# The scan masks of a segment sum and maximum are read from PSUM copies, and GpSimd opens with 26 small scatters

## The diff under test

The mask chunk that a scan reads is first copied by VectorE from SBUF to PSUM. For phase 0 that is a 104-column copy for each chunk and kind into bank 7, each followed by a wait; for phase 1 it is four copies of 416 columns into banks 0 to 3, ahead of the chunks, whose loop is now unrolled. The other operands of the scans (`xs`, the carried column and the output in `sc`) stay in SBUF. GpSimd issues 26 indirect scatters of zeros into scratch DRAM tensors, with between 16 and 128 rows and 16 to 128 columns, after its addition to `xn` and before its first scatter of the sort, and waits for all of them.

```diff
--- before.py
+++ after.py
@@ -86,6 +86,10 @@
     scan_dram = [nc.dram_tensor(f"scanned_rows{h}", [ROWS + P + 2, 2 * F], f32, kind="Internal").ap()
                  for h in range(PH)]
 
+    trials = [128, 128, 128, 127, 127, 125, 125, 126, 124, 120, 120, 112, 112, 96, 64, 64, 32, 20, 16, 16]
+    wide = [128, 128, 64, 64, 16, 16]
+    trial_dram = [nc.dram_tensor(f"trial{n}", [P, F], f32, kind="Internal").ap() for n in range(len(trials))]
+    wide_dram = [nc.dram_tensor(f"wide{n}", [P, w], f32, kind="Internal").ap() for n, w in enumerate(wide)]
     ctx = ExitStack()
     with ctx:
         def sb(name, shape, dt):
@@ -199,6 +203,8 @@
         pN = banks[:, 7, 0:NT]
         pX = banks[:, 7, :].rearrange("p (k n) -> p k n", k=4)
         pF = banks[:, 4:8, :]
+        pM = [banks[:, 7, kind * CH:(kind + 1) * CH] for kind in range(2)]
+        HALF = NCH // 2 * CH
 
         s_const = sem("s_const")
         s_castc = sem("s_castc")
@@ -238,6 +244,8 @@
         s_xs = [sem(f"s_xs{b}") for b in range(2)]
         s_open = sem("s_open")
         s_half = sem("s_half")
+        s_mask = sem("s_mask")
+        s_probe = sem("s_probe")
         s_sc = sem("s_sc")
         s_so = [sem(f"s_so{b}") for b in range(2)]
         s_nf = sem("s_nf")
@@ -413,6 +421,14 @@
             nc.gpsimd.tensor_tensor(xn[:], xn[:], b2b[:].unsqueeze(1).to_broadcast([P, NT, D]),
                                     ALU.add).then_inc(s_xb, 1)
 
+            for n, rows in enumerate(trials):
+                g.indirect_dma_start(trial_dram[n], bass.IndirectOffsetOnAxis(prow[0:rows, 0:1], 0),
+                                     zeros[0:rows, 0:F], None).then_inc(s_probe, 16)
+            for n, w in enumerate(wide):
+                g.indirect_dma_start(wide_dram[n], bass.IndirectOffsetOnAxis(prow[:, 0:1], 0),
+                                     zeros[:, 0:w], None).then_inc(s_probe, 16)
+            g.wait_ge(s_probe, 16 * (len(trials) + len(wide)))
+
             def scatter(i, j, ph, tiles=K, parts=P):
                 g.wait_ge(s_feat[j], 16 * (i + 1))
                 g.wait_ge(s_pos, J * i + j + 1)
@@ -626,13 +642,17 @@
             keep_flat = keep[:].rearrange("p h r -> p (h r)")
             keepm_flat = keepm[:].rearrange("p h r -> p (h r)")
 
-            def scans(k, b, ph, kind, features):
-
-
-                rows = bass.ds(R * ph + k * CH, CH)
+            def chunk_mask(k, kind):
+
+                nc.vector.tensor_copy(pM[kind], (keep_flat, keepm_flat)[kind][:, bass.ds(k * CH, CH)]).then_inc(s_mask, 1)
+                v.wait_ge(s_mask, 2 * k + kind + 1)
+
+            def scans(b, masks, kind, features):
+
+
                 for f in features:
                     last = nc.vector.tensor_tensor_scan(
-                        sc[:, b, :, kind * F + f], (keep_flat, keepm_flat)[kind][:, rows], xs[:, b, :, f],
+                        sc[:, b, :, kind * F + f], masks[kind], xs[:, b, :, f],
                         sc[:, 1 - b, CH - 1, kind * F + f:kind * F + f + 1],
                         (ALU.mult, ALU.min)[kind], (ALU.add, ALU.max)[kind])
                 return last
@@ -665,9 +685,10 @@
 
                             v.wait_ge(s_open, 1)
                             v.wait_ge(s_half, 2 * k + 1 + part // 2)
+                            chunk_mask(k, part // 2)
                         n = FP // J
                         f0 = FP * (part % 2) + n * j
-                        done = scans(k, b, 0, part // 2, range(f0, f0 + n))
+                        done = scans(b, pM, part // 2, range(f0, f0 + n))
                         if j == J - 1 and part % 2:
                             done.then_inc(s_half, 1)
                             if part == 3:
@@ -773,17 +794,22 @@
             sort_round(ROUNDS - 1, last=True)
 
 
-            def scan_chunk(k, b, m):
-
+            def scan_chunk(k):
+
+                b, m = k % 2, NCH // 2 + k // 2
+                rows = slice(k % (NCH // 2) * CH, (k % (NCH // 2) + 1) * CH)
+                masks = [banks[:, 2 * kind + k // (NCH // 2), rows] for kind in range(2)]
                 v.wait_ge(s_xs[b], 16 * (m + 1))
                 v.wait_ge(s_sc, NCH + k)
                 v.wait_ge(s_so[b], 16 * m)
-                scans(k, b, 1, 0, range(F))
-                scans(k, b, 1, 1, range(F)).then_inc(s_sc, 1)
-
-            with v.Fori(0, NCH // 2) as m:
-                scan_chunk(2 * m, 0, NCH // 2 + m)
-                scan_chunk(2 * m + 1, 1, NCH // 2 + m)
+                scans(b, masks, 0, range(F))
+                scans(b, masks, 1, range(F)).then_inc(s_sc, 1)
+
+            for kind, of in enumerate((keep, keepm)):
+                for n in range(2):
+                    then(nc.vector.tensor_copy(banks[:, 2 * kind + n, 0:HALF], of[:, 1, n * HALF:(n + 1) * HALF]))
+            for k in range(NCH):
+                scan_chunk(k)
             crossing(1)
             change(1)
```

## What the kernel has to compute

```python
def reference(x, src, dst, edge_attr_32, u, W1, b1, W2, b2):      # names shortened
    ...
    row = src                                   # 212500 edges, 12500 nodes
    seg_sum = segment_sum(edge_attr, row, num_segments=N)           # 32 features
    seg_max = segment_max(edge_attr, row, num_segments=N)
    cnt = segment_sum(ones, row, num_segments=N)
    seg_mean = seg_sum / maximum(cnt, 1.0)
    seg_max = where(cnt > 0, seg_max, 0.0)
    h = concatenate([seg_sum, seg_max, seg_mean, u[batch]], axis=1)
    h = relu(h @ W1 + b1)
    return layernorm(x + h @ W2 + b2)
```

## Where the time went without the edit

| what | value |
|---|---|
| median of 3 runs | 2769.5 us (2769.31 to 2772.32) |
| profiled execution, span | 2771.3 us |
| PE busy | 1888.7 us (68%) |
| DVE busy | 1584.0 us (57%) |
| ACT busy | 1129.3 us (41%) |
| POOL busy | 2058.0 us (74%) |
| chain that ended last, by engine | POOL 45%, issue 33%, DMA 8%, PE 6%, DVE 4% |

### Its profile

How to read it: one execution, slowest core, us unless ns; L and a number is a source line. 1 busy time by engine, 2 the same in 40 slices (tenths; PEclk the granted TensorE clock), 3 DMA queues, 4 the chain that set the end, 5 groups by cost and what they waited for, 6 DMA issues and landing times.

```text
span 2771.3 us, 55304 instructions
## 1 busy us (share of the span) xinstructions
PE 1888.7 (68%) x12948; PEld 1393.0 (50%) x12948; DVE 1584.0 (57%) x7527; ACT 1129.3 (41%) x3242; POOL 2058.0 (74%) x1881
## 2 busy tenths in 40 slices
PE   5877777777777777777777767777788884000088
PEld 4665555555555555655555545555566663000055
DVE  9966555555555444446677766777533331995046
ACT  6854444444444444444444444444444442000022
POOL 2077777777777777777777777777777777998775
PEclk9998888877887777767777778787755555555555
DMA  2000000000001101112122222122211111463122
GB/s 66 0 24 24 24 24 24 25 24 24 24 24 26 25 25 25 25 25 75 31 93 99 74 99 97 52 99 74 75 26 25 25 25 54 188 251 143 25 42 49
DMA packets 141543, 150.99 MB, mean 54 GB/s; under 512 B 50923, under 2 KB 133926, under 8 KB 137382
## 3 DMA queue, kind: packets, MB, share of 16 engines
q1 hardware_dynamic: 81926, 116.52, 12.2%
q0 software_dynamic: 59552, 33.87, 5.6%
HBM read 65.12 MB, written 85.12 MB: 54 GB/s over the span
## 4 chain that ended last, share of the span: by engine, by line
POOL 45%; issue 33%; DMA 8%; PE 6%; DVE 4%; ACT 1%; DVEq 1%; POOLq 1%; ACTq 0%; SPq 0%
POOL sorted_rows L421 39%; POOL gs L463 6%; DMA sorted_rows<-feat,pos 4%; DMA gs<-scanned_rows,ga 3%; DVE cn_hi L518 2%; PE banks L936 1%; PE banks L931 1%; ACT table L1070 1%; PE banks L943 1%; PE banks L910 1%; DMA gs<-scanned_rows,gb 1%; PE banks L920 1%; PE banks L918 1%; DVE picked L603 1%; PE banks L880 1%
## 5 line engine op out<-in xcount | busy, mean ns | idle before, releaser
L421 POOL DMA_INDIRECT sorted_rows<-feat,pos x1661 | 1698.3, 1022 | 606.6 <-issue 486.7
L936 PE MATMUL banks<-table,loTf 128*128 128x98 f32 x3328 | 901.4, 362 | 0.0
L936 PEld LDWEIGHTS banks<-table,loTf 128*128 128x128 f32 x3328 | 690.5, 256 | 0.1
L931 PE MATMUL banks<-oh_hi,oh_lo 128*128 128x98 bf16 x1664 | 442.5, 266 | 248.3 <-ACT table L1070 246.7
L1057 ACT ACTIVATE loT<-banks 128x512 bf16<-128x512 bf16 x416 | 248.5, 597 | 718.1 <-PE banks L910 716.7
L1070 ACT ACTIVATE table<-banks 128x98 f32<-128x98 f32 x1664 | 423.3, 254 | 156.2 <-PE banks L931 148.3
L611 DVE CAST pos<-posf 128x4 int32<-128x4 f32 x416 | 76.2, 183 | 677.9 <-DMA sorted_rows<-feat,pos 671.2
L603 DVE SCALAR_TENSOR_TENSOR picked<-banks,oh_hi 128x98 f32<-128x98 f32 x1664 | 330.1, 254 | 221.7 <-PE banks L937 217.3
L937 PE MATMUL banks<-oh_hi,earlier 128*128 128x98 bf16 x1664 | 443.1, 266 | 0.0
L931 PEld LDWEIGHTS banks<-oh_hi,oh_lo 128*128 128x128 bf16 x1664 | 201.9, 121 | 470.3 <-ACT table L1070 462.9
L1061 ACT ACTIVATE earlier<-banks 128x512 bf16<-128x512 f32 x416 | 248.6, 597 | 336.8 <-PE banks L920 336.3
(11 more groups left out here) (146 smaller groups left out, 2147.4 us busy)
## 6 DMA issues: line engine op xcount, KB each, us to landing
scanned_rows<-sc SPq DMA_DIRECT2D x16, 3328.0 KB, 10.5
xs<-sorted_rows SPq DMA_DIRECT2D x16, 1664.0 KB, 9.2
sorted_rows<-feat,pos POOLq DMA_INDIRECT x1661
feat<-in_edge_attr SPq DMA_DIRECT2D x415, 64.0 KB
out<-xs SPq DMA_DIRECT2D x13, 224.0 KB, 2.5
gs<-scanned_rows,ga POOLq DMA_INDIRECT x98, 2.5
gs<-scanned_rows,gb POOLq DMA_INDIRECT x98, 2.5
sc<-in_src SPq DMA_DIRECT2D x1, 416.0 KB, 3.2
```

What stands on the lines that cost most here:

```text
L421: g.indirect_dma_start(rows_dram[ph], bass.IndirectOffsetOnAxis(pos[0:parts, j, k:k + 1], 0), feat[0:parts, j, k, :], None).then_inc(s_sca ...
L931: mm(C, oh_lo[:, j, :, k], oh_hi[:, j, :, k], start=False, stop=True, skip_group_check=True).then_inc(s_C, 1)
L936: mm(row, loTf[:, j % 2, k, :], table[:, k % 2, :], start=True, stop=False)
```

## Timing with the edit

Change in run time: -3.7%.

The changed kernel takes 2666.27 us (median of 4 runs, 2665.0 to 2668.67) against 2769.4 us for the kernel before in the same comparison: a ratio of 0.9631, 95% interval 0.9618 to 0.9645. The profiled execution spans 2662.9 us beside 2771.3 us.

A forecast was written before the change was run, and what follows sets the result against it. After the sort, GpSimd sets the end and VectorE's scans hold it back, likeliest through two SBUF inputs. Sum: 2769.5 - 77 - 5 + 5 + 5 = about 2698 us, range 2678 to 2732 us.

The forecast's parts named there:

- small terms around this mechanism: Beside the 77 us after the sort: 5 us less in the sort, 5 us more for scans, 5 us more for opening scatters.
- The gathers beside the scans after the sort: Phase 1: unblocked, 98 gathers at 1.26 us end near 2471 us; the row fix starts near 2541 us, 77 us less.
- its rival: Scans keep GpSimd out for other operands while new scatters delay the sort: no gain, about 2800 us; chance of slower 0.05.
- The time of a scan: VectorE's scans: a pitch of about 335 ns expected from PSUM, as before, with 5 us added in case of more.
- The safety term: Scans from PSUM: 20 ns more on each would cost 5 us at the end, added to the forecast.
- The four copies into PSUM: Before the scans after the sort: the copies fall into the 23.27 us in which VectorE waits for its first chunk.
- The scans inside the sort: Scatters cost 1.32 us with scans, 1.29 us without; some of that 15 us may come back, 5 us taken.
- The opening scatters: Before the sort: 26 scatters need 33 us on idle GpSimd from 40 to 141 us; 5 us added for possible delay, at worst 30 us.

## Looking back

### Why the prediction was wrong in size: the sort won four times what was taken, and PSUM made the scans shorter

The change puts the masks of the segment scans into PSUM. The main cause of the gain of 103 us is that unbroken rows of VectorE's scans with mask and data both in SBUF shut GpSimd out of its indirect DMAs, for 18.7 to 20.2 us at a time after the sort, and scans with the mask in PSUM do not, although their data, carried column and output stay in SBUF. Between the profiled executions 84.3 us were won after the sort and 20.2 us beside the scans inside it. With the 26 scatters of zeros that open the changed kernel taken out, the gain was whole (ratio 0.9628 beside 0.9631), and with them alone there was none (1.0001).

The step that failed is the size of the small terms around this mechanism, above all the sort: of at most 15 us that might come back there the forecast took 5 us and gave no reason for taking a third, and 20.2 us came back.

1. **The gathers beside the scans after the sort: right in mechanism.** The forecast was that the gathers, of which one stood for 18.75 us beside each chunk, would run at their pitch of 1.26 us and leave the row fix, the read of one row per partition that stands behind them in GpSimd's stream, to wait for the last store only. So it was: none is longer than 1.00 us, and the fix follows the store. From the last scatter of the sort to the fix the kernel took 272.0 us before and 187.7 us after, 84.3 us less; 5.6 us of it are the shorter scans of point 2, and the other 78.7 us stand beside the 77 us forecast for this step. The forecast named the SBUF inputs as the likeliest reason, and its rival was that a scan keeps GpSimd out for its other operands. With only the maximum scans reading PSUM, one gather per chunk stood for 8.4 to 9.1 us, just beside the sum scans, while before both kinds of scan held them: it is the place of the mask, and the rival falls. And when nothing moved to PSUM but VectorE made a short break after every 8 scans, no gather took longer than 1.37 us, and the kernel took 2692.6 us (0.973). The Trainium skill, page "SBUF — State Buffer", section "Who interferes with whom", says that a VectorE instruction with two SBUF inputs contends with a GpSimd instruction that reads SBUF, since its second input comes over an interface that the two share, while one with at most one SBUF input, outside the modes in which VectorE uses two ports for one tensor, does not. By that rule the gathers go free with the mask in PSUM; the trace agrees, 0.95 us beside the scans after and 18.75 us before.

2. **The time of a scan: wrong sign.** The forecast took 335 ns a scan from either memory and 5 us more for safety. The 512 scans after the sort took 173.6 us with the masks in SBUF and 168.0 us with them in PSUM: 5.6 us less instead of 5 us more. Of it 4.5 us are the scans themselves, 334 ns from one start to the next before and 325 ns after; 1.1 us are the breaks between the chunks, 0.18 to 0.26 us before and 0.09 us after. The break goes with the unrolled loop and not with PSUM: with all masks in SBUF and the loop unrolled it is 0.09 us too. The safety term was also reckoned wrongly: 20 ns on each of 512 scans are 10 us, not 5 us. The four copies into PSUM cost nothing: they take 2.5 us of VectorE's wait for the first chunk, and from the last scatter to the first scan it is 8.9 us beside 9.1 us.

3. **The scans inside the sort: the term that was mis-sized most.** 15 us were read as the most that could come back, from the rates of two stretches (1.32 us a scatter with scans, 1.29 us without), and 5 us were taken, without a reason. The stretch with scans won 20.2 us, so the bound was too low as well: the stretch without scans is no undisturbed one, as an undisturbed scatter and its gap take 1.27 us. The limit of the stretch is GpSimd's chain of scatters, 0.97 us each and 0.30 us between them, and whatever lengthens one lengthens the sort. What would have sized it better was in the trace before: scatters that begin beside a scan are on average 0.12 us longer than 0.97 us, 15.7 us in all, and the excess of all 528 in the stretch adds up to 28.9 us; it fell to 9.0 us. With the masks of the scans inside the sort alone back in SBUF the stretch took 700.6 us again (702.0 us before, 681.7 us with them in PSUM), the excess was 27.6 us, and the kernel took 2686.0 us (0.9689). The 16 mask copies inside the sort cost nothing that shows: the scatters gained 19.9 us, about what the stretch gained.

4. **The opening scatters: right that they lie off the path, and 5 us were kept for nothing.** They took 40 us instead of the 33 us forecast, two of them 2.6 us each, and were through at 81 us; the first scatter of the sort starts at 141.24 us (141.21 us before).

The sum: 15.2 us for the sort, 10.6 us for the scans and 5 us for the opening scatters make 30.8 us, and the measured 2666.3 us lie 31.7 us below the forecast 2698 us. The range ended 20 us below the forecast, so the three together fell outside it. These terms are read from the profiled executions, which lie 108.4 us apart where the medians lie 103.1 us apart, so the match to a microsecond is in part luck. What stays open is 4.1 us ahead of the first scan in the profiled executions; two kernels that run the same code up to there, with masks in SBUF and no opening scatters, differ by 7 us in that part, so it is no effect of the change that these runs can show.

### What to carry to other kernels

Where GpSimd issues indirect DMAs and bounds the kernel, look in the timeline for long or lengthened issues and ask what VectorE does beside them: here scans with both inputs in SBUF were the ones that cost most, and one operand moved to PSUM (20 copies in all) gave 103 us back, or breaks in the long rows after the sort, with nothing moved, 74 us. Size such a term by the excess of the single issues over their undisturbed duration, summed over the stretch, and not by comparing the mean rates of two stretches. The same kind of excess stays in the changed kernel ahead of the scans, 47.9 us over the first 848 scatters; what causes it was not tried.

### What the runs showed of the hardware that was not expected

- A gather was held for far more than one scan of 0.33 us: once it stood, it stood to the end of the unbroken row, 18.7 to 20.2 us in rows of 64 scans, 8.4 to 9.1 us in rows of 32. The hold does not begin with the row: after the break between two chunks (0.18 to 0.26 us) one or two gathers of 0.97 to 1.07 us pass, though scans are running again, and the one that stands begins 2.2 to 3.6 us after the row's first scan.
- A break that is only VectorE waiting for its own last scan is enough: 32 scans with three such breaks inside took 0.4 us longer, and gathers then took 0.95 to 1.37 us. Whether the break ends a hold, or the row of 8 scans (2.8 us) is over before one sets in, these runs do not tell apart.
- A scan with one input in PSUM is some 9 ns shorter than with both in SBUF (325 ns beside 334 ns from start to start, 10.5 us beside 10.8 us for 32).
- Short rows of four scans (1.45 us) inside the sort lengthened the scatters that began beside them by 0.12 us on average, 2.16 us being the longest scatter of the stretch. Beside the long rows after the sort a held gather cost 17.8 us and more, so the price of the same scans grows with the length of the row.
- A comparison of one SBUF tensor with a column (`ohr`) beside a scatter lengthened it as well, by 59 ns on average over 45 scatters with no operation on two SBUF tensors beside them.
